# Weighted values of the attention heads: one product per tile, or two products of 64 head features each

**Profiler page.** One profiled execution on the slowest core, in us unless ns is written; L12 is line 12 of the kernel. 1 busy time (PEld: TensorE's weight loads), 2 busy tenths in 40 slices (PEclk: granted clock), 3 DMA queues, 4 the chain that ended last, 5 costly groups with the idle time before them and its releaser, 6 DMA issues. The chain is left out here.

```text
span 610.5 us, 11977 instructions
## 1 busy us (share of the span) xinstructions
PE 591.4 (97%) x4263; PEld 424.1 (69%) x4263; DVE 448.5 (73%) x853; ACT 275.9 (45%) x461; POOL 212.4 (35%) x176
## 2 busy tenths in 40 slices
PE   8998999999999999999999999999999999989996
PEld 4456677766677766668888887666666666558884
DVE  4886988788877677477655556678768778889985
ACT  2256344445544445464444324333333333567772
POOL 3220445554445544427644421000000000037994
PEclk9999999999999999999999999999999999999998
DMA  8931577555666554000320002253435334000001
GB/s 265 350 122 28 208 280 283 205 209 214 231 265 238 229 209 163 18 0 1 100 83 0 0 1 81 81 175 115 132 101 160 109 135 118 18 1 1 1 2 60
DMA packets 26268, 76.18 MB, mean 125 GB/s; under 512 B 7056, under 2 KB 7184, under 8 KB 26240
## 3 DMA queue, kind: packets, MB, share of 16 engines
q1 hardware_dynamic: 26240, 75.82, 36.3%
HBM read 74.79 MB, written 1.02 MB: 124 GB/s over the span
## 5 line engine op out<-in xcount | busy, mean ns | idle before, releaser
L1332 PE MATMUL acc<-zT,woring 128*128 128x448 f32 x240 | 98.2, 552 | 0.0
L488 POOL TENSOR_TENSOR rstd<-mv,half 112x1 f32<-112x1 f32 x32 | 17.6, 551 | 227.0 <-DVE mv L862 215.7
L1367 PE MATMUL bank<-xT,wring 128*128 128x384 f32 (+1 forms) x304 | 90.9, 441 | 0.6 <-ACT xT L642 0.6
L508 POOL TENSOR_TENSOR regB<-regB 128x1536 bf16<-128x1536 bf16 (+1 forms) x18 | 49.9, 2770 | 115.9 <-DVE regB L978 115.9
L1367 PEld LDWEIGHTS bank<-xT,wring 128*128 128x128 f32 x304 | 53.0, 190 | 34.6 <-issue 7.8
L1332 PEld LDWEIGHTS acc<-zT,woring 128*128 128x128 f32 x240 | 43.1, 189 | 34.6 <-issue 33.5
L1379 PE MATMUL bank<-wring,xT 128*128 128x128 f32 x512 | 60.5, 276 | 0.0
L1379 PEld LDWEIGHTS bank<-wring,xT 128*128 128x128 f32 x512 | 58.7, 192 | 0.0
L509 POOL TENSOR_TENSOR regA<-regB 128x1536 bf16 (+2 forms) x18 | 50.9, 2827 | 3.6 <-POOL regB L508 2.9
L929 DVE TENSOR_TENSOR smM<-bank,near 128x112 f32<-128x112 f32 x32 | 8.8, 274 | 54.7 <-PE bank L1448 33.3
L1373 PE MATMUL bank<-x_step,wring 128*128 128x384 f32 x128 | 43.9, 486 | 0.0
(11 more groups left out here) (194 smaller groups left out, 1223.8 us busy)
## 6 DMA issues: line engine op xcount, KB each, us to landing
wring<-wqkv SPq DMA_DIRECT2D x16, 768.0 KB, 4.9
regB<-wf SPq DMA_DIRECT2D x16, 768.0 KB, 6.4
wg<-wg SPq DMA_DIRECT2D x16, 768.0 KB, 8.0
regB<-words SPq DMA_DIRECT2D x128, 66.0 KB, 2.3
woring<-wo SPq DMA_DIRECT2D x32, 256.0 KB, 2.7
wring<-wq SPq DMA_DIRECT2D x16, 384.0 KB, 3.2
krT<-scales SPq DMA_DIRECT2D x16, 192.0 KB, 3.2
regB<-scales SPq DMA_DIRECT2D x16, 192.0 KB, 3.2
```

What stands on the lines that cost most here:

```text
L488: nc.gpsimd.tensor_tensor(rstd[:, t:t + 1], mv[:, t, 1:2], half[:, 0:1], ALU.pow).then_inc(rstd_ready, 1)
L508: link(nc.gpsimd.tensor_tensor(qr[:, cc], absw[s][:, cc], qd[:, cc], ALU.add))
L1332: last = mm(acc[o][:, 0:NT], woring[s][:, o * P:(o + 1) * P], zT[:], start=False, stop=at(j, HEADS - 2))
L1367: last = mm(packed(bq, tiles), w[:, k * P:(k + 1) * P], later((spread, dense)[n](xT[:, k, :], tiles)), start=(k == 0), stop=(k == KD - 1))
```

**Starting point.**

| what | value |
|---|---|
| median of three runs | 612.55 us |
| the profiled execution's own time | 612.19 us |
| its span in the profile | 610.5 us |
| TensorE busy (PE) | 591.4 us, 97% |
| TensorE weight load (PEld) | 424.1 us, 69% |
| VectorE (DVE), ScalarE (ACT), GpSimd (POOL) | 73%, 45%, 35% |
| granted TensorE clock, mean | 0.997 of full speed (2.4 GHz) |
| the weighted values, L1322: 256 matmul records | 34.9 us busy |

**Computes.**

```python
def _L0_attn_ref(x, W_K, W_Q, W_V, W_O):          # layer 0; layer 1 has the same line
    ...
    attn = jax.nn.softmax(masked / jnp.sqrt(jnp.float32(d_head)), axis=-1)
    z = jnp.einsum('biqp,biph->biqh', attn, v)
    z_flat = jnp.transpose(z, (0, 2, 1, 3)).reshape(b, pos, -1)
    out = jnp.einsum('df,bqf->bqd', W_O, z_flat)
    return out
```

**Change tried.** The product of a tile is done as two, for head features 0 to 63 and 64 to 127. Each has 64 columns of the values as weights and the same 112 moving columns, and each writes its 64 partitions of the same place in PSUM. The order of the work and the waits are as before.

```diff
                 for t in range(TILES):
 
                     b = bk if last_head and t >= 2 else bq
-                    last = mm(b[:, tok(t)], vv[s][:, t, :], smT[:, t, :], start=True, stop=True)
+                    for c in range(2):
+                        half_ = slice(c * DH // 2, (c + 1) * DH // 2)
+                        last = mm(b[half_, tok(t)], vv[s][:, t, half_], smT[:, t, :], start=True, stop=True)
                     if t == TILES - 1 or (last_head and t == 1):
                         last.then_inc(A[n]["pv_done"], 1)
```

**Estimate beforehand.** The prediction took TensorE to bound the kernel. About 8.5 slots a head instead of 8 cost 1.8 us at 110 ns or save 1.8 us at 97 ns, nearly cancelling: 613.0 us, range 610.0 to 616.5.

**Effect.** New time over old: 1.0055, so slower.

The kernel with the change takes 617.06 us (median of 20 runs, 614.55 to 619.37), where the kernel before takes 613.47 us beside it (20 runs): ratio 1.0055, 95% interval 1.0042 to 1.0069. It is slower by about 3.6 us. The profiled execution took 616.17 us, its span is 614.4 us, 3.9 us more than before.

The account below looks back on a forecast made before the run.

Parts of the forecast that it names:

- TensorE bounds the kernel without a gap around the change: TensorE is busy 97% of the span and its groups follow without a gap, so the weighted values' cost enters the time.
- The halves overlap: Weighted values: 16 half records, first alone, then one half's second beside the other's first, about 8.5 slots instead of 8.
- the lower figure of the prediction: Weighted values of a head at 97 ns a slot, if halved loads leave only streams: 0.82 us, 1.8 us less overall.
- half slot too many: Weighted values: staggered pairing of the half records was to take about 8.5 slots instead of 8.
- The scores, at 12 ns a record, show two column groups at once: Block scores: 32 records of 28 columns take 0.38 us, 12 ns each against 23 ns in sequence, so two groups run together.
- The strongest way to the other side: Weighted values: halves of 64 columns do not overlap; 256 more records of 94 to 110 ns add 24 to 28 us.
- The two nearly cancel: Weighted values: extra half slot against faster slots from halved loads, 1.8 us more or less for 32 heads, slightly slow side.
- the case that was given a chance of 0.15: Whole kernel: slower by over 0.5%, chance 0.15.
- The same cost for all 32 heads: Weighted values: 0.06 us more for a head at 110 ns a slot, taken as 1.8 us for 32 heads.

**Why the change made the kernel slower, and where the prediction failed.**

The main cause is the passage between widths. For each head the change puts four products, done as eight halves of 64 columns, between groups of 128 columns. At each change of width the next weight load no longer runs hidden under the stream ahead of it; it starts together with its own stream, and 0.09 us later than the rhythm of the streams would have it. Behind the passage it lies open, 0.05 us for 64 columns and 0.09 us for 128. Measured alone, the same split products in an order with one more pair of passages (tiles 0 and 2 in halves instead of tiles 0 and 1) took 627.37 us instead of 618.07 us: 0.29 us a pair over 32 heads, and 0.33 us a pair in the timelines of the two runs. This fits what the Trainium skill states in its page "TensorEngine Tiling (Array Packing)", under Key Properties: changing the tiling mode, not just the tile, drains TensorE. The trace agrees: load and stream start together behind both passages, where in the kernel before the load ran 0.32 us ahead at the first place and 0.10 us at the second.

Point by point:

- *TensorE bounds the kernel without a gap around the change, and what the weighted values cost there goes into the time.* Right in the first layer, where fourteen heads lose 0.22 us each. In the second layer there is a gap, as the weighted values wait for the eviction of the queries, and a head loses some 0.03 us. The losses read from TensorE's starts come to 3.5 us in all, beside 3.6 us between the medians (617.06 and 613.47 us).
- *The halves overlap, the first record alone and then in pairs, in about 8.5 slots of 97 to 110 ns.* The overlap is right, the count is not: the half records start in eight pairs, one every 0.096 us, close to the 0.094 us that 112 columns need as a stream. The first pair takes 0.15 us, since its load lies open. Where no passage back follows (the values products behind them in halves too), the group takes 0.82 us, for 0.88 us before. That the lower figure of the prediction, 8.5 slots of 97 ns, is 0.82 us too is luck: its half slot too many stands where 0.05 us of open load belong.
- *The scores, at 12 ns a record, show two column groups at once.* Misread. In the trace before, behind the first four, four score records at a time start within 0.02 us, and each next four 0.032 us after them; 28 columns take 0.023 us as a stream, so four column groups run side by side. At that rhythm 32 records take 0.26 us; the other 0.13 us of the 0.38 us are the edges of that group, which the mean hid.
- *The strongest way to the other side, no overlap and 24 to 28 us more.* It didn't happen: 256 more records, but 31.6 us of busy time for 34.9.
- *The two nearly cancel, slightly on the slow side; 613.0 us, 610.0 to 616.5.* Here it failed. The sum held only the slots inside the group and put the edges at nothing. In the first layer they measured 0.09 us at the passage in, 0.10 us at the passage back (0.92 us for the group where it takes 0.82 us without), and 0.09 us of weight load in the open behind it. These 0.28 us, less the 0.06 us that the group itself saves, are the 0.22 us that a head lost. (The 0.05 us of open load at the passage in are already taken off these 0.06 us, so a pair of passages costs 0.33 us in all and the faster halves alone would save 0.11 us.) The measured 617.06 us lies 0.6 us above the range, and the loss of 0.55% (0.42 to 0.69%) falls just inside the case that was given a chance of 0.15.
- *The same cost for all 32 heads.* Wrong for the second layer. There the passage in was free, since the weighted values wait for the eviction of the queries and their load lay open already; the faster half products, 0.06 us, paid for most of the 0.09 us behind the passage back.

The trace before had the sign in it. The scores of 32 columns follow a group of 128 columns too, and there the first load and the first stream both start at 160.92 us, while the load of the weighted values started 0.32 us ahead of its stream:

```profile
160.92 0.35 PEld L1448 LDWEIGHTS bank<-kT,qT 128*32 128x32 f32 x32
```

The last values record ahead of them starts at 160.71 us, so 0.20 us pass to the first score where values records follow each other every 0.11 us: the same 0.09 us. The prediction took from the scores that columns run side by side, and didn't look at how that group begins.

What supports the cause from the other side: with the values products in halves as well, so that the passage back disappears, the kernel took 610.32 us, 0.4% below the kernel before (ratio 0.9960, 0.9941 to 0.9979). With only two of the four tiles in halves, next to each other, it still lost 5.4 us: half the split products, the whole pair of passages.

**What to carry to other kernels.**

Price a change of matmul width by its edges first: here a pair of passages between 128 and 64 columns cost 0.29 us by the times and 0.33 us by the traces, whether one split product stood between them or four. Four split products between two wide groups don't earn the passages back. Inside the group a whole product takes 0.22 us and a split one 0.19 us; with the 0.33 us a pair, some twelve would be needed to break even, an estimate that no run here tried. So put groups of one width next to each other, or take the neighbours along: with the values products behind them in halves too, the kernel took 610.32 us, 2.4 us less than before. Before predicting, look in the trace whether the first weight load of such a group starts ahead of its stream or together with it.

**What the runs showed of the hardware that was not expected.**

- Two halves of 64 columns beat one whole product per column streamed: records of whole products came every 112 ns, with 112 moving columns and with 128 alike, so the moving columns don't set that rhythm. Pairs of half records came every 96 ns with 112 moving columns and every 109 ns with 128, close to the 94 and 108 ns that these need at 0.84 ns a column. What sets the 112 ns, the load of 128 columns or something else, was not tried alone. The values products of a head went from 3.68 us to 3.59 us in halves, the 0.09 us lost ahead of the scores included.
- Halves overlap even where they aren't neighbours in the queue: with eight half records of one side followed by eight of the other (629.94 us, one run) the sixteen took 1.35 us, with the passage back in it, where one after another they would need 1.5 us. The Trainium skill states in "TensorEngine Tiling (Array Packing)", under Key Properties, that different tiles can run loads and matmuls in parallel; the runs agree, and of the two orders tried the alternating one of the change was the faster: 0.92 us, passage back included.
